# Four slots of four banks for the score blocks that have no other TensorE work beside them, and an earlier start of the exponentials without a bias

**Profiler page.** The page is one execution under the profiler, slowest core; times in us unless marked ns, Lnnn a source line. Parts: engine busy times, 40 slices in busy tenths (PEclk is TensorE's granted clock), DMA queues, the critical chain, the costliest instruction groups (busy, mean ns, idle before and its releaser), DMA issues.

```text
span 2746.2 us, 31568 instructions; the slowest of 8 cores (2727.7 to 2746.2 us)
## 1 busy us (share of the span) xinstructions
PE 2201.7 (80%) x10600; PEld 830.3 (30%) x10600; DVE 580.8 (21%) x1309; ACT 2068.2 (75%) x2746; POOL 145.9 (5%) x201
## 2 busy tenths in 40 slices
PE   5868787877777787878777877767675899999997
PEld 2212122212111222111121211101111677777775
DVE  4322122222111222222122211101011122222221
ACT  2999999999999999999999999999995111111110
POOL 0000000000000000000100000000000011111000
PEclk9797676768667675756586677555565899999999
DMA  9999999999999999999500000120001588888872
GB/s 198 130 108 115 120 126 123 121 119 123 116 122 121 125 120 119 117 120 118 74 20 0 20 1 20 35 99 12 0 12 44 181 263 253 253 254 252 255 243 73
DMA packets 38165, 324.57 MB, mean 118 GB/s; under 512 B 8784, under 2 KB 9680, under 8 KB 25712
## 3 DMA queue, kind: packets, MB, share of 16 engines
q0 software_dynamic: 16224, 157.39, 48.2%
q1 hardware_dynamic: 21056, 164.98, 18.5%
q10 hardware_dynamic: 720, 0.08, 0.0%
HBM read 443.70 MB, written 159.73 MB: 220 GB/s over the span
## 4 chain that ended last, share of the span: by engine, by line
ACT 46%; PE 38%; issue 12%; DVE 1%; DMA 1%; another core or an unknown queue 0%; POOL 0%; ACTq 0%; DVEq 0%; POOLq 0%; SPq 0%
ACT EA L578 22%; ACT EB L578 20%; PE PS L529 10%; PE PS L541 10%; PE PS L447 9%; PE PS L276 5%; ACT EA L574 2%; ACT EB L574 2%; PE PS L403 1%; PE PS L297 1%; PE PS L378 1%; PE PS L503 1%; DMA XA<-x 0%; PE PS L484 0%; PE PS L393 0%
## 5 line engine op out<-in xcount | busy, mean ns | idle before, releaser
L447 PE MATMUL PS<-AR 64*128 64x512 bf16 x4096 | 1095.9, 522 | 448.9 <-ACT EA L578 241.6
L578 ACT ACTIVATE EA<-PS 128x1536 bf16<-128x1536 f32 x580 | 957.6, 1651 | 29.9 <-PE PS L447 25.4
L578 ACT ACTIVATE EB<-PS 128x1536 bf16<-128x1536 f32 x580 | 858.6, 1480 | 30.0 <-PE PS L447 29.1
L447 PEld LDWEIGHTS PS<-AR 64*128 64x128 bf16 x4096 | 171.1, 99 | 1137.7 <-issue 1135.1
L276 PE MATMUL PS<-XLT,WR 128*128 128x512 bf16 x768 | 297.5, 476 | 6.0 <-DVE VB L743 2.1
L626 ACT ACTIVATE AR<-PS,B1C 128x320 bf16<-128x320 f32 x128 | 67.5, 527 | 226.3 <-PE PS L529 226.3
L541 PE MATMUL PS<-AR,WR 128*128 128x320 bf16 x1664 | 229.9, 299 | 0.0
L529 PE MATMUL PS<-AR,WR 128*128 128x320 bf16 x1600 | 224.0, 301 | 1.0 <-DVE AR L884 1.0
L632 ACT ACTIVATE XR<-PS,B2C 128x320 f32<-128x320 f32 x32 | 16.9, 527 | 270.7 <-PE PS L541 270.7
L541 PEld LDWEIGHTS PS<-AR,WR 128*128 128x128 bf16 x1664 | 162.1, 98 | 61.9
L529 PEld LDWEIGHTS PS<-AR,WR 128*128 128x128 bf16 x1600 | 157.3, 98 | 62.4 <-issue 1.3
(11 more groups left out here) (118 smaller groups left out, 1238.7 us busy)
## 6 DMA issues: line engine op xcount, KB each, us to landing
w1b<-w1t POOLq DMA_DIRECT2D x64, 1024.0 KB, 19.2
w2b<-w2t POOLq DMA_DIRECT2D x64, 1024.0 KB
WR<-w2b SPq DMA_DIRECT2D x26, 2048.0 KB
WR<-w1b SPq DMA_DIRECT2D x25, 2048.0 KB
XA<-w1b SPq DMA_DIRECT2D x7, 2048.0 KB, 10.0
XA<-w2b SPq DMA_DIRECT2D x6, 2048.0 KB, 10.1
XA<-x SPq DMA_DIRECT2D x16, 512.0 KB, 52.4
XR<-x SPq DMA_DIRECT2D x16, 512.0 KB, 44.2
```

The lines of the kernel that those rows point to most:

```text
L447: mm = e.matmul(PS[:, (n % 2) * 4 + i, :], kb[w % 2][hp:hp + 64, gb // 2, t0 * P:(t0 + 1) * P], QB[w % 2][hp:hp + 64, ga // 2, :], start=T ...
L578: e.activation(EO[n % 2][:, 0:size * 512], scores, AF.Exp, accum_out=ZC[:, w % 2, r, i:i + 1]).then_inc(aE, 1)
```

**Timings so far.**

| | before |
|---|---|
| time, median of 3 (range) | 2743.15 us (2742.09 to 2745.97) |
| profiled execution: its own time | 2747.8 us |
| its span, slowest core | 2746.2 us |
| spans of the 8 cores | 2727.7 to 2746.2 us |
| ScalarE busy | 2068.2 us (75%) |
| TensorE matmuls busy | 2201.7 us (80%) |
| VectorE busy | 580.8 us (21%) |
| exponentials without bias (L578), first to last | 207.7 to 2100.7 us |
| ScalarE idle before them, waiting for scores (L447) | 54.5 us, 104 times |
| chain that ended last | ScalarE 46%, TensorE 38%, issue 12% |

**Computes.**

```python
# x: (2, 8192, 1024); hid 1024, heads 16, d 64; LayerNorm ahead of both layers
x = x + attn(layernorm(x))
x = x + moe(layernorm(x))        # router logits, argmax, one of 8 experts, 1024 -> 4096 -> 1024, relu

def attn(X):                     # n, l = 2, 8192
    Q = ((X @ W_q + b_q) * scale).reshape(n, heads, l, d)      # a plain reshape:
    K = ((X @ W_k + b_k) * scale).reshape(n, heads, l, d)      # a head is 512 rows of X
    V = (X @ W_v + b_v).reshape(n, heads, l, d)
    scores = einsum('neax,nebx->neab', Q, K)                   # 8192 x 8192 for each head
    A = softmax(scores, axis=2)                                # over a
    out = diagonal(A)[..., None] * V                           # only the diagonal is used
    return out.reshape(n, l, hid) @ W_o + b_o
```

**Modification.** A block that begins at least two blocks after the fill has run out, and before the next tail may begin, is cut into four slots of four banks. Odd slots of such a block take banks 4 to 7, so bank 7 is lent: TensorE first waits until the last piece of other work is out of it, and the next piece waits (`lent`) until ScalarE has finished the last slot that used it. When all fill of a head is issued, `next(fill, -64)` opens the same form up to the head's end. The order of the narrow slot sizes now goes by the slot number, not by the block. The fifth sum of a block that has only four slots is set to zero by VectorE. PLAIN becomes 12, 0, 0, 0: in head 0 the test of the bound comes ahead of block 12 instead of 18, in the others ahead of block 0 instead of 2.

```diff
@@ -42,10 +42,10 @@
 
 
 
+
 SLOTS = ((3, 3, 4, 3, 3), (3, 3, 3, 4, 3))
+WIDE = (4, 4, 4, 4)
 SPB = 5
-SPH = 64 * SPB
-SPT = 16 * SPB
 
 
 SPARE = {3: 1.5, 4: 2.5}
@@ -65,7 +65,7 @@
 
 
 LIMIT = 60.0
-PLAIN = (18, 2, 2, 2)
+PLAIN = (12, 0, 0, 0)
 
 LAST_BANKS = (6, 4, 0)
 ALL_BANKS = (7, 6, 5, 4, 3, 2, 1, 0)
@@ -117,7 +117,7 @@
         XLT = S("XLT", [P, DC, WT], BF16)
         VB = S("VB", [P, DC, WT], BF16)
         SA = S("SA", [P, DC, P], BF16)
-        EO = [S("EA", [P, 2048], BF16), S("EB", [P, 1536], BF16)]
+        EO = [S("EA", [P, 2048], BF16), S("EB", [P, 2048], BF16)]
         PROD = S("PROD", [P, 2, WT], F32)
         X1T = S("X1T", [P, DC, P], F32)
         BO = S("BO", [P, 1024], F32)
@@ -210,6 +210,13 @@
 
         MARK = {}
 
+        BLOCK = {}
+
+        def slots_done(w, t):
+
+            n, sizes = BLOCK[w, NG * t + NG - 1]
+            return n + len(sizes)
+
         def piece_done(u):
 
             eg, i = divmod(u, NPC)
@@ -229,11 +236,14 @@
 
         @blk.tensor
         def _(e):
-            ring, base, kM = ALL_BANKS, 0, 0
+            ring, base, kM, lent = ALL_BANKS, 0, 0, 0
 
             def bank():
 
-                nonlocal kM
+                nonlocal kM, lent
+                if lent > 0:
+                    e.wait_ge(aE, lent)
+                    lent = 0
                 if kM - base >= len(ring):
                     e.wait_ge(vM, kM - len(ring) + 1)
                 kM += 1
@@ -430,15 +440,20 @@
                 else:
                     first = tail(w - 1, 3, w, 0)
                 fill = chain(first, *[tail(w, t, w, t + 1) for t in range(3)])
-                spare, hold = 0.0, 0
+
+                spare, hold, quiet = 0.0, 0, 64
                 for r in range(64):
                     t0, gb = divmod(r, NG)
+                    wide = quiet <= r < hold
+                    if wide:
+                        e.wait_ge(vM, kM)
+                    BLOCK[w, r] = n, WIDE if wide else SLOTS[n % 2]
                     if r < NG and r % 2 == 0:
                         while ("d", w, r // 2) not in MARK:
                             next(fill)
                         e.wait_ge(vM, MARK["s", w, r // 2])
                     ga = 0
-                    for size in SLOTS[r % 2]:
+                    for size in BLOCK[w, r][1]:
                         if n >= 2:
                             e.wait_ge(aE, n - 1)
                         for i in range(size):
@@ -451,15 +466,17 @@
                             ga += 1
                         mm.then_inc(pSCR, 1)
                         n += 1
+                        if wide and n % 2 == 0:
+                            lent = n
                         spare = min(spare + SPARE[size], SPARE[size] + 1.0)
                         begun = False
                         while spare > 0 and r >= hold:
-                            cost = next(fill, 0)
+                            cost = next(fill, -64)
                             if cost is None:
                                 if begun:
                                     break
                             elif cost < 0:
-                                hold = -cost
+                                hold, quiet = -cost, r + 2
                             elif cost == 0:
                                 break
                             else:
@@ -565,8 +582,9 @@
             def exps(w, r, less):
 
                 t0, gb = divmod(r, NG)
-                for i, size in enumerate(SLOTS[r % 2]):
-                    n = SPH * w + SPB * r + i
+                first, sizes = BLOCK[w, r]
+                for i, size in enumerate(sizes):
+                    n = first + i
                     b0 = (n % 2) * 4
                     e.wait_ge(pSCR, n + 1)
                     scores = PS[:, b0:b0 + size, :].rearrange("p a b -> p (a b)")
@@ -765,10 +783,14 @@
                 n = 4 * w + t
                 e.wait_ge(sXR[t], 16 * (w + 1))
                 step(e.tensor_tensor(XR[:, t, :], XR[:, t, :], BO[:], ALU.add))
-                e.wait_ge(aE, SPH * w + SPT * (t + 1))
+                e.wait_ge(aE, slots_done(w, t))
                 step(e.reduce_sum(ZS[:], ZC[:, w % 2, NG * t:NG * (t + 1), :], axis=AX))
                 step(e.reciprocal(ZS[:], ZS[:]))
                 e.tensor_tensor(DGT[:], ZS[:], NUM[:, w % 2, t, :], ALU.mult).then_inc(vDG, 1)
+
+                for r in range(NG * t, NG * (t + 1)):
+                    if w + 2 < NR and len(BLOCK[w, r][1]) == SPB > len(BLOCK[w + 2, r][1]):
+                        e.memset(ZC[:, w % 2, r, SPB - 1:SPB], 0.0).then_inc(vI, 1)
                 b = bank()
                 e.tensor_copy(WRS[:], bf(b)[0:NG, 0:P]).then_inc(vM, 1)
                 pieces(pw, q, 0)
@@ -824,6 +846,7 @@
                                        ALU.mult, ALU.add).then_inc(vSL, 1)
 
             e.memset(ZERO[:], 0.0).then_inc(vI, 1)
+            e.memset(ZC[:], 0.0).then_inc(vI, 1)
             for tc in range(4):
                 tile_moments(0, tc)
             tile_scales()
```

**Forecast.** The prediction took ScalarE's exponentials to bound the four heads. Wide blocks -4.2 us, bias removal -5.4, early numerators -0.3 and exits +2 summed to -8 us: 2735.3 us, range 2729.5 to 2741.5.

**After the run.** Change in run time: -0.33%.

| | before | after |
|---|---|---|
| time, median of 10 runs | 2744.13 us | 2736.18 us |
| ratio of the compared runs | | 0.9967, 95% interval 0.9957 to 0.9977 |
| profiled execution: its own time, span of the slowest core | 2747.8, 2746.2 us | 2733.1, 2731.5 us |
| mean of the eight cores' spans, over runs | 2737.7 us | 2728.0 us |
| mean granted TensorE clock, over cores and runs | 0.752 | 0.759 |

The kernel is 0.33% faster, 8 us.

What follows compares the result with a forecast made beforehand.

Steps and rivals of the forecast that it cites:

- Behind the heads nothing changed: Everything after the four heads: the forecast had no change in time there.
- The term for the wide blocks: Quiet blocks of the heads: four wide slots save about 0.11 us a block, some 38 blocks, -4.2 us.
- That ScalarE sets the pace: The four heads: ScalarE's exponentials set the pace, busy all 7.60 us of the quiet window, TensorE 5.09 us.
- What an exit costs: About a dozen exits from wide blocks: the first tail piece waits for the lent bank, 0.2 to 0.4 us, +2 us.
- The slower outcome: Exits: late tails gather where TensorE limits, a microsecond and more each, 2750 us; chance of slower 0.03.
- What the bias costs: Head starts: bias adds 0.09 us a slot, 0.45 us a block; twelve blocks lose it, -5.4 us.
- net terms: Heads: wide blocks -4.2 us against exits +2 us; bias removal -5.4 us with early numerators -0.3 us.

**Why the prediction was right, and where its terms were off.**

**Main cause.** The changed kernel takes 2736.18 us instead of 2744.13 us (ratio 0.9967, 0.9957 to 0.9977) because ScalarE, whose exponentials set the pace of the four heads, has less to do in both ways that the diff names, and most of that lasts to the end. Blocks in four slots take 7.40 us instead of 7.58: in the profiled executions the 50 of them inside the heads are 9.6 us shorter. The six blocks of head 0 that lose their bias give 2.6 us, and the starts of heads 1 to 3 give 1.4 us. Of these 13.6 us, 3.9 us come back in the 184 other blocks of a core, 2.65 of them in the blocks right behind the wide ones, and the heads keep 9.6 us. Behind the heads nothing changed (644.5 and 645.3 us), as forecast. The forecast was -8 us, 2735.3 us; measured were -8 us.

That it came so near is in part luck. The term for the wide blocks was 5.3 us too small. Two errors the other way make up for most of that: at the starts of heads 1 to 3 the six blocks without a bias were to give 2.7 us, and with three wide blocks (0.5 us) beside them only 1.4 us are left; and 3.9 us come back in other blocks, where the forecast had 2 us.

**That ScalarE sets the pace: right, where TensorE has no other work.** In the quiet stretches, those without other TensorE work, ScalarE is busy throughout, and what its instructions lose, the block loses. In the blocks with other work it waits for scores in part, 57.3 us a core in all before and 61.8 us after.

**What a wide block saves: the mis-sized term.** The forecast had 0.11 us, from two single distances between starts, each read to 0.01 us and multiplied by four, and 38 blocks, so 4.2 us. Over six blocks in a row the saving is 0.18 us, and there are 53 (28 of them in head 3): 9.5 us. The narrow quiet block was taken at 7.57 us (measured 7.58) and the wide one at 7.46 (measured 7.40): a 2048-wide exponential that follows another one starts 1.85 us behind it, not 1.865.

**What an exit costs: right, and parity does decide it.** The forecast had 2 us, because behind a wide block the first piece of a tail waits for the lent bank. At five of sixteen tails that piece, a transpose, waits about 1.06 us, and ScalarE then stands 0.25 to 0.44 us; these are tails whose last wide slot lay in the lent bank. With the last block ahead of each tail left narrow these waits are gone, the eleven blocks behind such exits are 3.0 us shorter in all, and the kernel takes 2735.91 us with 15 wide blocks fewer, worth 15 x 0.18 = 2.7 us. The slower outcome that the forecast allowed for, a microsecond and more at each exit, did not come: the worst exit costs 0.52 us.

One reading under this term was wrong. The forecast took 0.42 + 1.01 = 1.43 us for the way of a narrow slot from release to full; but the 0.42 us are TensorE's idle time, most of it ahead of the release. These two lines, of the kernel before, stand around one refill (its matmuls run from 568.81 to 569.82 us):

```profile
568.42 0.25 ACT L578 ACTIVATION_READ_ACCUMULATOR EB<-PS 128x1 f32 x1
...
569.93 1.50 ACT L578 ACTIVATE EB<-PS 128x1536 bf16<-128x1536 f32 x1
```

The slot is free at 568.67 us and full 1.15 us later, and the exponential that reads it starts at 569.93 us. So about 0.1 us is to spare, and the conclusion holds that a delay of 0.4 us shows.

**What the bias costs: right in size, but at the start of a head it does not stay saved.** A slot with a bias starts 0.09 us later after its predecessor. The Trainium skill ("ScalarE: Activation LUTs", section "What ACT_TABLE_LOAD costs") puts a bias that is read per partition at about 93 ns an instruction, and the trace's 0.09 us agree. What twelve such blocks bring to the whole kernel depends on the rest. Mean of the eight spans, by which parts are in:

```
                                     narrow blocks only    with the wide blocks
bias as before                            2737.7 us             2734.6 us
head 0 without it from block 12           2736.3                2731.3 (two runs)
heads 1 to 3 without it from block 0      not tried             2731.2
both                                      2736.6                2728.0
```

Beside the wide blocks each of the two is worth 3.2 to 3.4 us, with an uncertainty of 1 to 1.5 us, which looks like the forecast's 2.7 and 3; without the wide blocks both together give 1.1 us. But for heads 1 to 3 the agreement is luck, since the gain is not in the blocks that lost their bias. In the profiled executions, against the kernel before, mean of the cores, with each core's time at half clock in all blocks but the wide ones:

```
                              wide    head 0,  starts of   184 other   time at
                              blocks  11-17    heads 1-3   blocks      half clock
before                                                                 901 us
wide blocks alone             -9.6    -0.4     -1.7        +7.5        898
and head 0 without the bias   -9.6    -2.6     -0.75       +7.0        895
and heads 1 to 3 without it   -9.7    -0.3     -0.9        +2.4        870
all of the change             -9.6    -2.6     -1.4        +3.9        868
```

(The third and fourth lines each add one part to the wide blocks alone.) The wide blocks and head 0 give the same in every kernel that has them. The starts of heads 1 to 3 gain 0.65 us from losing their bias in one pair of these kernels and lose 0.75 us in the other. What sets the kernels apart beyond that is how much comes back in blocks whose program is the same in all.

On the metric, the slowest core, neither half shows: the wide blocks alone 1.0003 (0.9993 to 1.0013), the bias alone 0.9997 (0.9987 to 1.0006), the whole 0.9967. So the forecast's sum is right while its net terms, 2.2 us for the wide blocks and 5.7 for the bias, can't be had one by one.

**A step the forecast left out.** The passage to the form without a bias stops ScalarE for 1.6 us. At block 2 of a head it fell into the first stretch in which TensorE has other work; at block 0 it falls where TensorE has none, and block 1 takes 8.46 us, with TensorE at half clock and full. ScalarE's waits there rise from 1.9 to 3.7 us over the three heads, which takes back most of what the six blocks save. With these blocks left biased the mean span was 3.4 us longer even so, but in the profiled executions 3.1 of 3.6 us lie in other blocks.

**Open.** Why less comes back when heads 1 to 3 start without the bias beside the wide blocks is not settled. What goes with it is the granted clock, a mean over the runs of 0.752 before, 0.754 with the bias alone, 0.755 with the wide blocks alone, 0.759 with both. The heads' time at half clock fell by 38 us a core in the profiled executions (1305 to 1267 us) while the heads got 9.6 us shorter, so the shortening by itself does not account for it. What raises the clock no run here separates.

**To carry to other kernels.**

Read what an instruction costs from the distance of starts over many of them, and count the places where a change acts from the condition in the program, not by eye from windows. Where a quick buffer is lent out in a quiet stretch, give it back one block before it is wanted: that cost nothing here and was worth as much as the 15 blocks forgone. Time the parts of a change on every core, not on the slowest alone: a gain of 6 us in the mean span stood beside a ratio of 1.0000 on the slowest core, whose interval was 0.23% to each side. And look where a gain lies: a total that agrees with a forecast can come from blocks that the change does not touch.

**What the runs showed of the hardware.**

A core's time goes with how long its TensorE was granted full clock. Over seven kernels' profiled executions, the kernel's own mean taken out, a core's time in the heads goes with its time at half clock in the blocks other than the wide ones (correlation 0.87, 0.15 us for each us at half clock); in the kernel before, the core with 865 us at half clock there needed 2032 us for the heads and the one with 925 us 2048 us.

One block shows it directly. Block 43 of head 1, which has other work of TensorE beside it, took 7.55 us on the 22 cores of these seven executions where the clock was full throughout it, and 9.64 us on the 20 where it was half throughout (7.54 to 7.56 and 9.53 to 9.69 us). On core 4 of the kernel before, at full clock, ScalarE is busy all 7.55 us and TensorE 5.53; on core 7, at half clock, TensorE is busy 9.31 of 9.69 us and ScalarE 7.97 (busy time of TensorE, its weight loads, VectorE, ScalarE and GpSimd, then the granted clock):

```profile
913.02:920.57 7.55, 5.53 (x29) 2.02 (x29) 3.20 (x6) 7.55 (x13) 0.49 (x1) 1.00 1.14 143
```

```profile
915.00:924.69 9.69, 9.31 (x30) 2.88 (x29) 3.08 (x6) 7.97 (x11) 0.49 (x1) 0.50 0.93 116
```
